# Query products ahead of the sums in TensorE's step of a graph attention kernel

### What is the reference?

```python
q_dst = Q[dst]
kt = _typed_transform(K[src], W_E[l], edge_type)
scores = jnp.sum(q_dst * kt, axis=-1) / scale
scores = scores * mu[l].T[edge_type]
m = jax.ops.segment_max(scores, dst, num_segments=N)
m = jnp.maximum(m, -1000000000.0)
e = jnp.exp(scores - m[dst])
s = jax.ops.segment_sum(e, dst, num_segments=N)
w = e / (s[dst] + 1e-10)
agg = jax.ops.segment_sum(V[src] * w[..., None], dst, num_segments=N)
```

### Which lines change?

In each of TensorE's steps the block for the query products (lag 1) is put ahead of the block for the sums (lag 15). The counter now rises at the second sum, ahead of the second clear; it rises at the query products only in steps that have no sums.

```diff
+                    if now := at(LAG_Q):
+                        n, slot, turn = now
+                        q_rows = [g.sums[:, bass.ds(words[w + j], D)] for j in range(2)]
+                        for ap in q_rows:
+                            t.lower_ap(ap)
+                        t.wait_ge(t_cast, n + 1)
+                        need(t, multiplied, n - TRIO_BACK[slot] + 1)
+                        for j in range(2):
+                            mm = t.matmul(ps[:, TRIO[slot], j * D:(j + 1) * D], hot_t[:, slot % HRING, j, :], q_rows[j],
+                                          start=True, stop=True)
+                        if not at(LAG_SUM):
+                            mm.then_inc(stepped, 1)
+
                     if now := at(LAG_SUM):
                         n, slot, turn = now
...
                         for j in range(2):
                             mm = t.matmul(own[j], hot[:, slot % HRING, j, :], wv[:, slot % WRING, j, :],
                                           start=False, stop=True, skip_group_check=True)
-                            if j == 1 and not at(LAG_Q):
+                            if j == 1:
                                 mm.then_inc(stepped, 1)
                             need(t, evacuated, 2 * n + j + 3 - SUM_BANKS)
                             clear(following[j])
-
-                    if now := at(LAG_Q):
...
-                        mm.then_inc(stepped, 1)
```

### What does the profiler show before the change?

The page is one execution under the profiler, slowest core; times in us unless marked ns, Lnnn a source line. Parts: engine busy times, 40 slices in busy tenths (PEclk is TensorE's granted clock), DMA queues, the critical chain, the costliest instruction groups (busy, mean ns, idle before and its releaser), DMA issues. The chain is left out here.

```text
span 7786.0 us, 128293 instructions
## 1 busy us (share of the span) xinstructions
PE 5937.0 (76%) x28010; PEld 4514.0 (58%) x28011; DVE 4566.4 (59%) x11079; ACT 3268.1 (42%) x10657; POOL 4062.4 (52%) x3930
## 2 busy tenths in 40 slices
PE   3566666787777777899777777779996777777897
PEld 3344444585555555789555555558894555555686
DVE  7233333446666666675466666666755666666698
ACT  0233333534554554323345554452243555444433
POOL 0666666355655555234555555552355666555343
PEclk9777777898998898999888998889997999888999
DMA  3334333576666666114766666651176666666211
GB/s 123 115 120 121 120 120 120 160 253 191 183 182 178 179 186 177 55 32 145 238 180 181 181 181 175 177 153 31 32 233 198 187 190 183 180 181 178 86 45 39
DMA packets 574993, 1165.93 MB, mean 150 GB/s; under 512 B 86615, under 2 KB 334127, under 8 KB 574751
## 3 DMA queue, kind: packets, MB, share of 16 engines
q0 software_dynamic: 239984, 774.78, 35.5%
q1 hardware_dynamic: 321359, 377.52, 14.4%
q10 hardware_dynamic: 13536, 12.33, 0.5%
HBM read 966.73 MB, written 204.00 MB: 150 GB/s over the span
## 5 line engine op out<-in xcount | busy, mean ns | idle before, releaser
L1621 POOL DMA_INDIRECT at_kv<-kv_table,at_stage x1664 | 1670.3, 1004 | 1204.2 <-issue 487.8
L1637 ACT COPY sums<-ps x2499 | 951.8, 381 | 2083.1 <-PE ps L1733 1147.7
L1718 PE MATMUL ps<-at_wv,at_hot 128*128 128x264 f32 x3328 | 1129.2, 435 | 316.0 <-DVE at_wv L1820 118.7
L1701 PE MATMUL ps<-zeros_b 128*128 128x264 bf16 x2508 | 749.9, 300 | 530.9 <-ACT sums L1637 270.5
L1621 POOL DMA_INDIRECT at_kv_last<-kv_table,at_stage_last x832 | 831.4, 999 | 589.2 <-issue 239.0
L1733 PE MATMUL ps<-sums,at_hot_t 128*128 x3328 | 1010.5, 433 | 46.5 <-issue 33.2
L764 POOL DMA_INDIRECT gc_rows<-x_scaled,gc_stage x832 | 801.7, 964 | 451.0 <-issue 218.5
L1718 PEld LDWEIGHTS ps<-at_wv,at_hot 128*128 128x128 f32 x3328 | 576.7, 209 | 605.3 <-issue 303.8
L1802 DVE TENSOR_TENSOR at_prod<-ps,at_kv 128x512 f32<-128x512 f32 x832 | 571.3, 687 | 410.2 <-remote 271.4
L1733 PEld LDWEIGHTS ps<-sums,at_hot_t 128*128 128x128 f32 x3328 | 653.3, 218 | 230.6 <-issue 65.9
L1701 PEld LDWEIGHTS ps<-zeros_b 128*128 128x128 bf16 x2508 | 262.5, 105 | 752.2 <-issue 340.2
(11 more groups left out here) (413 smaller groups left out, 11361.0 us busy)
## 6 DMA issues: line engine op xcount, KB each, us to landing
kv_table<-pj_v_next SPq DMA_DIRECT2D x98, 396.0 KB, 3.5
kv_table<-pj_k_next SPq DMA_DIRECT2D x98, 384.0 KB, 2.8
at_hot_t<-hot_columns SPq DMA_DIRECT2D x104, 256.0 KB
at_kv<-kv_table,at_stage POOLq DMA_INDIRECT x1664
at_hot<-hot_rows SPq DMA_DIRECT2D x104, 256.0 KB
at_rec<-block_records SPq DMA_DIRECT2D x104, 226.0 KB
kv_table<-pj_v SPq DMA_DIRECT2D x49, 396.0 KB, 3.2
kv_table<-pj_k SPq DMA_DIRECT2D x49, 384.0 KB, 2.6
```

The source lines that it names most:

```text
L1621: nc.gpsimd.indirect_dma_start(kv[:, 2 * k + j, :], None, g.tab_d.rearrange("t n c -> (t n) c"), bass.IndirectOffsetOnAxis(index, 0)).then ...
L1637: act.copy(dest, source).then_inc(evacuated, 1)
L1701: return t.matmul(bank, g.zeros_b[:, 0:P], g.zeros_b[:], start=True, stop=True, skip_group_check=True)
L1718: mm = t.matmul(own[j], hot[:, slot % HRING, j, :], wv[:, slot % WRING, j, :], start=False, stop=True, skip_group_check=True)
```

### How long did it take before?

| what | us |
|---|---|
| median of 3 runs (7768.27 to 7789.09) | 7778.76 |
| the profiled execution, its time | 7787.77 |
| the profiled execution, its span | 7786.0 |
| TensorE busy (matmul) | 5937.0 (76%) |
| VectorE busy | 4566.4 (59%) |
| ScalarE busy | 3268.1 (42%) |
| GpSimd busy | 4062.4 (52%) |

### What did the forecast say?

The prediction took the edge loop as bound by a ring of waits between TensorE, VectorE and ScalarE. Of at most some 680 us in fillable waits it took three tenths, 200 us, giving 7580 us, range 7400 to 7740 us.

### Did it help?

Change in run time: -1.4%.

The changed kernel took 7675.5 us (median of 9 runs, 7633.18 to 7712.88) against 7780.68 us (10 runs): a ratio of 0.986, with a 95% interval of 0.9833 to 0.9886, or 105 us less. The profiled execution took 7656.52 us, its span was 7654.8 us, and the mean granted TensorE clock 0.891, as good as unchanged.

The account below looks back on a forecast made before the run.

Parts of the forecast that it names:

- the waits before the sums can be filled: Edge loop, TensorE: waits for VectorE and ScalarE, 50.3 + 43.6 us in 1200, can be filled by query products.
- the products' own waits are nearly always met: Edge loop, TensorE: one-hot cast and older product are nearly always ready before the sums' operands; no size put on them.
- The rival that the prediction named: Edge loop: products put first wait for VectorE's product, hold up ready sums, and loads lose cover; 7840 us, slower at 0.09.
- some of it comes back in the softmax steps: Softmax steps: TensorE then waits for VectorE's maxima, so part of the saved time returns; no size of its own.
- the waits before the clears shrink by up to a product each: Edge loop, TensorE: 31 waits of clears for ScalarE's copies lose up to 1.2 us each, 37 us in 1200.
- most of the unexplained ones too: Edge loop, TensorE: the 52.3 us in 1200 of unexplained time before clears may go likewise.
- the gathers limit the gain: Edge loop, GpSimd: gathers already take 227 of 400 us, with 172.3 us idle between, so most of the gain returns.
- three tenths of a sum of at most 680 us: Edge loop: share of the fillable waits, at most 184 us of 1200 or some 680 of 4420, taken as 200 us.

### Why was the prediction right in direction, and why the gain was half the size?

**The main cause.** The kernel became 105 us faster (0.986, 0.9833 to 0.9886) because TensorE, where it had stood waiting for the weighted values of a step's sums, now does the query products of that step first. The idle time before the sums fell from 494.9 to 92.4 us. Most of that came up again at other places (351 us before the products, 67 us before the softmax matmuls), and TensorE's idle time as a whole went from 1849 to 1840 us only. Of the 131 us by which the two profiled executions differ, 122 us stand as shorter busy time: fewer sums have the longer record of one behind a wait, and fewer matmuls ran at the lower granted clock. How much of the second is the order's doing is not shown. With the gathers of each pass cut to the first 32 the same change of order shows plainly: TensorE's idle time fell from 1330.5 to 1136.2 us, 194 of 201 us gained between the profiled executions. That the order does it, and not the counter's earlier signal that came with it, was shown on the chip: with the new order and the signal left at the end of the step the ratio was 0.9893, with the early signal in the old order 1.0098, and two kernels with the same two counters and different orders took 7938.07 (old) and 7727.98 us (new).

**What the change is.** TensorE's endless sequence stays products, sum, clear, sum, clear, products, and so on. What is new is that the products of a pair come before the sums that used to precede them, half a step sooner, while address loads and softmax matmuls now stand between clears and products, no longer between products and sums. So it takes no operation off TensorE; it chooses which operation meets the wait at the head of a step.

**Right: the waits before the sums can be filled.** The prediction put the waits for VectorE and ScalarE before the sums at 94 us in 1200, 1.1 to 1.2 us each, the length of the products. In the whole execution these waits fell from 356 to 71 us, and with those that the profile gave no releaser the idle time before the sums fell by 402 us.

**Wrong: the products' own waits are nearly always met.** This is the step that failed. The prediction said that the cast and the older product are ready before the operands of the sums, and put their waits at nothing in its sum. In the kernel after, the idle time before the products rose from 67.2 to 417.8 us: 101.8 us until ScalarE's cast of their one-hots, 99.3 us until VectorE's product had freed their PSUM bank, 210.2 us without a releaser (no signal seen to end them), 194 of them in the steps of an address load (1.62 us a load, now in front of the products). The rival that the prediction named, products that wait for VectorE and loads that lose their cover, was at work, but ate a part of the gain and not the whole. With the cast one step earlier and most of the products' addresses loaded a step ahead, the idle time at the head of the steps fell from 510 to 343 us and the ratio to 0.9717 (0.9698 to 0.9737), another 1.4%, as much as was missing. Which of the two moves gave it, and whether it needs the new order, is not shown: in the old order products waited 3 us for the cast, but 136 us without a releaser stood before the sums. Nor do these waits alone halve the gain: with the gathers cut, 335 us still stood before the products, and the order gained 196 us.

**Right, but without a size: some of it comes back in the softmax steps.** The prediction expected TensorE to wait for VectorE's maxima there. Its idle time before those matmuls rose from 42 to 109 us.

**Wrong: the waits before the clears shrink by up to a product each, 37 us in 1200, and most of the unexplained ones too.** They fell from 530.9 to 506.5 us only. They hang on ScalarE's copies, and these on late signals of TensorE: 786 us of ScalarE's waits ahead of the copies, 3.6 us each on average, ended with a signal that came well after the matmul's recorded end, and after the change still 794 us. Of the 530.9 us before the clears 464 us ended with a copy that had such a wait or stood right behind one. A product of 1.2 us that stands elsewhere did not shorten that. With the gathers of each pass cut to the first 32, these waits were gone, and those before the clears were 34 us in the old order and 32 in the new.

**Half right: the gathers limit the gain.** The prediction took GpSimd's pace as the limit. VectorE's products waited for gathered rows only 22.1 us in the first two passes before the change, so that is not how they bite. Without most of the gathers the new order gains 196 us (6767.72 to 6571.64 us), close to the 200 us forecast; with them 105. What they add is waits that the order did not fill: the late signals, 786 us with the gathers and none without. Whether it is their traffic (178 GB/s in the middle edge pass, 44 in that of the old order with one turn of gathers) or GpSimd's instructions that holds the signals up, no run here parts.

**The size of the forecast.** The forecast of 7580 us took off 200 us, three tenths of a sum of at most 680 us, a share that no row gave; the 7840 us of the rival rested on no sum either. The range, 7400 to 7740 us, held the time partly by luck: the factor was a guess, where the products' waits could have been listed one by one from the order of ScalarE's step: the cast comes fourth of five operations there, and the products need it in the next step of TensorE.

### What carries over to other kernels?

When an operation is moved in front of a wait, list what it waits for itself, with the place of each producer in its engine's step, and the address loads that will now stand in front of it: here 351 of the 402 us that left the sums came up again before the products. Moving the producer and the loads ahead too gave as much as the move itself (0.986 to 0.9717). Add up the engine's whole idle time before and after: a wait that is gone from one line may stand before another. Sort waits by length before a filler is counted against them: those of 1.1 us before the sums were filled by 1.2 us of work, while those before the clears, which hung on ScalarE's waits of 3.6 us, stayed.

### What did the hardware show that was not expected?

- TensorE's signals reach ScalarE late while gathers run, almost 9 us after the matmul's record at one place in the trace of the kernel after (3991.62 to 4000.35 us), and the total is large: 786 us before, none with the gathers cut to one turn, where the kernel was 1016 us shorter. In the traces before and after, with the DMA rate taken over 5 us to either side of the matmul's recorded end, no copy waited for a signal over 1.5 us late where it was under 100 GB/s (70 and 52 of 1248 pairs); between 200 and 240 GB/s 32% and 27% did. What holds the signals up stays open.
- The granted clock falls in such stalls. In the trace of the kernel after, TensorE stood idle from 3994.72 to 4000.79 us; the granted clock was 2.4 GHz from 3985 to 3998.2 us and 1.2 GHz from 3998.4 to 4005.1 us. In the middle edge pass before, with idle stretches before sums and clears, it was 0.88 on average, a mix of the two levels; in that of the old order with one turn of gathers it was 0.98, and a query product's mean record fell from 433 to 385 ns. It does not go by the sum of the idle time alone: with the cast and loads moved ahead it was 0.87 in that pass, with less idle time (318 us, 1403.0 less 1084.5) than the changed kernel had at 0.89 (357 us, 1408.0 less 1050.7).
- A load of 24 addresses took TensorE 1618 ns, 67 ns an address, and one of 16 took ScalarE 1021 ns, 64 ns. The Trainium skill, page "Runtime: NRT & Kernel Launch", section "Instruction fetch mechanics", gives some 200 ns a register for TENSOR_LOAD, even in bulk; for these loads from a table in SBUF the trace differs, and the measurement decides.
